# Retention block on one core: contiguous column copies of q and k, and two unread dense matmuls per chunk

**Profiler page.** How to read it: one execution, slowest core, us unless ns; L and a number is a source line. 1 busy time by engine, 2 the same in 40 slices (tenths; PEclk the granted TensorE clock), 3 DMA queues, 4 the chain that set the end, 5 groups by cost and what they waited for, 6 DMA issues and landing times.

```text
span 4060.9 us, 142357 instructions
## 1 busy us (share of the span) xinstructions
PE 3850.9 (95%) x61812; PEld 3624.1 (89%) x61812; DVE 2462.6 (61%) x7599; ACT 2005.1 (49%) x4114; POOL 1814.7 (45%) x1462
## 2 busy tenths in 40 slices
PE   7999999999999999999999899999999989999899
PEld 6888988889888998889988799987999879998799
DVE  4566655666555765557655676556765567555665
ACT  4525665256652566425664256642566425663255
POOL 1117831278212782227722277222772227722277
PEclk9969999699995999959998699985999869998799
DMA  3322223222232222322223222322223222232221
GB/s 101 96 82 66 81 77 97 80 70 75 83 95 78 69 76 89 91 78 72 71 89 92 79 70 71 96 86 75 72 69 99 85 74 75 74 97 82 72 76 58
DMA packets 436589, 326.80 MB, mean 80 GB/s; under 512 B 24576, under 2 KB 435456, under 8 KB 435968
## 3 DMA queue, kind: packets, MB, share of 16 engines
q1 hardware_dynamic: 435968, 317.70, 26.1%
HBM read 212.75 MB, written 104.86 MB: 78 GB/s over the span
## 4 chain that ended last, share of the span: by engine, by line
PE 87%; DVE 6%; ACT 3%; POOL 1%; issue 1%; DMA 1%; SPq 0%; ACTq 0%; DVEq 0%
PE ps L489 40%; PE ps L508 16%; PE ps L585 15%; PE ps L521 12%; PE ps L481 4%; DVE probs L841 3%; DMA v_chunk<-v_rows 1%; ACT img L732 1%; DVE h_t L830 1%; POOL act_t L441 1%; ACT act_t L736 0%; ACT img L678 0%; ACT shared L689 0%; ACT h_t L650 0%; DVE bn L764 0%
## 5 line engine op out<-in xcount | busy, mean ns | idle before, releaser
L841 DVE TENSOR_TENSOR probs<-ps,decay 80x800 f32<-80x800 f32 x1024 | 966.8, 978 | 442.5 <-PE ps L508 441.4
L508 PE MATMUL ps<-img 32*80 32x80 f32 x20480 | 694.6, 290 | 61.7 <-DVE probs L841 37.1
L508 PEld LDWEIGHTS ps<-img 32*80 32x80 f32 x20480 | 600.7, 191 | 155.1 <-issue 57.1
L407 POOL TENSOR_TENSOR shared<-shared,v_bias 128x512 f32<-128x512 f32 x200 | 257.9, 1290 | 1010.9 <-ACT shared L689 1010.9
L441 POOL TENSOR_TENSOR act_t<-img,act_t 128x512 fp32r<-128x512 f32 x400 | 517.4, 1294 | 404.8 <-ACT act_t L736 385.8
L732 ACT ACTIVATE img<-ps,up_bias 128x256 f32<-128x256 f32 x800 | 332.2, 466 | 659.4 <-PE ps L489 659.4
L489 PE MATMUL ps<-h_t,w_qkv 128*128 128x256 f32 x4800 | 649.8, 289 | 3.2 <-ACT img L678 2.5
L585 PE MATMUL ps<-w_down,act_t 128*128 128x256 f32 x4800 | 624.3, 286 | 28.9 <-POOL act_t L441 21.0
L521 PE MATMUL ps<-probs,v_chunk 80*32 80x80 f32 x20480 | 617.9, 284 | 22.2 <-DMA v_chunk<-v_rows 14.6
L585 PEld LDWEIGHTS ps<-w_down,act_t 128*128 128x128 f32 x4800 | 586.1, 191 | 42.8 <-ACT img L732 24.5
L830 DVE TENSOR_TENSOR h_t<-ps,h_t 128x512 fp32r<-128x512 f32 x400 | 276.4, 691 | 563.0 <-ACT h_t L650 562.2
(11 more groups left out here) (66 smaller groups left out, 4011.3 us busy)
## 6 DMA issues: line engine op xcount, KB each, us to landing
v_chunk<-v_rows SPq DMA_DIRECT2D x512, 200.0 KB, 2.8
img<-in_x SPq DMA_DIRECT2D x232, 256.0 KB, 2.8
v_rows<-shared SPq DMA_DIRECT2D x200, 256.0 KB, 2.2
out<-img SPq DMA_DIRECT2D x200, 256.0 KB, 2.2
shared<-in_x SPq DMA_DIRECT2D x168, 256.0 KB, 2.9
img<-in_L_conv_ffn_w SPq DMA_DIRECT2D x2, 512.0 KB, 8.2
img<-in_L_conv_qkv_w SPq DMA_DIRECT2D x1, 768.0 KB, 6.5
img<-in_L_conv_proj_w SPq DMA_DIRECT2D x1, 256.0 KB, 7.0
```

The costliest lines, as they stand in the source:

```text
L407: return pool.tensor_tensor(dst, src, row[:, :].unsqueeze(1).broadcast_to([P, T, C]), ALU.add)
L508: last = pe.matmul(pairs[pair_slot(i, e // PAIR)][:, e % PAIR, l * W:(l + 1) * W], k[rows, l], q[rows, l], start=True, stop=True, skip_gro ...
L841: dve.tensor_tensor(probs[:, i % 2, heads].rearrange("p e (l n) -> p e l n", l=LINES), pairs[pair_slot(i, j)][:, :, 0:CH].rearrange("p e ( ...
```

**Timings so far.**

| | before |
|---|---|
| median of 3 runs | 4072.4 us (4054.12 to 4083.09) |
| profiled execution, own time | 4062.97 us |
| span of its trace | 4060.9 us |
| TensorE matmul busy (PE) | 3850.9 us, 95% |
| TensorE weight load busy (PEld) | 3624.1 us, 89% |
| VectorE busy (DVE) | 2462.6 us, 61% |
| ScalarE busy (ACT) | 2005.1 us, 49% |
| GpSimd busy (POOL) | 1814.7 us, 45% |
| granted clock by 40 slices of the span, in tenths | `9969999699995999959998699985999869998799` |
| share of the chain that ended last | PE 87%, DVE 6%, ACT 3%, POOL 1% |

**Task.**

```python
h = layer_norm(x, ln1_g, ln1_b)
q, k, v = jnp.split(h @ qkv_w + qkv_b, 3, axis=-1)      # heads: [B, n, H, W, 32]
qk_h = jnp.einsum('bnhwc,bnHwc->bnhHw', q, k) * decay_h[None, :, :, :, None]
out_h = jnp.einsum('bnhHw,bnHwc->bnhwc', qk_h, v)
qk_w = jnp.einsum('bnhwc,bnhWc->bnhwW', q, k) * decay_w[None, :, None, :, :]
out_w = jnp.einsum('bnhwW,bnhWc->bnhwc', qk_w, v)
x = x + ((out_h + out_w) * 0.5 @ proj_w + proj_b) * gamma
h = layer_norm(x, ln2_g, ln2_b)
out = x + gelu(h @ ffn_w1 + ffn_b1) @ ffn_w2 + ffn_b2
```

**Modification.** For every column chunk (16 to 47) the 5 columns of q and of k are first copied into `cols`, a double buffer that lies in the memory of `h_t`, which the middle stage does not use. ScalarE and GpSimd make the copies: for chunks 16 to 31 ScalarE copies k, and q of every third chunk, and GpSimd q of the others; for chunks 32 to 47 GpSimd copies q, and k of the even ones, and ScalarE k of the odd ones. The copy of chunk i+1 waits for the scores of chunk i-1, and comes on its engine ahead of the store or the addition of chunk i-1. The scores then read `cols`. Besides, ahead of TensorE's wait for the products in `values`, chunks 12 to 47 get two matmuls of 128 x 128 by 256 columns from `w_up` into the bank that the values then overwrite.

```diff
+    IDLE_WORK = 2
     BETWEEN = list(range(RING_FIRST, LAST_PASS)) + BEFORE_C
+    ON_ACT, ON_POOL = "scalar", "gpsimd"
+    COPIES = {i: (ON_ACT if i % 3 == 2 else ON_POOL, ON_ACT) if i < 2 * CHUNKS else
+              (ON_POOL, ON_ACT if i % 2 else ON_POOL) for i in range(FIRST_COL, LAST_PASS)}
...
+        cols = nc.alloc_sbuf_tensor_at("cols", [P, 2, 2, CH], F32, offset=nc.sbuf_base - 4 * KC * STRIP * 4)
...
+        def columns_free(eng, b, i):
+            eng.wait_ge(qkv_taken, taken_no(b, STRIPS, 0))
+            if i >= FIRST_COL + 2:
+                eng.wait_ge(scores_done, chunk_no(b, i - 2) + 1)
...  (GpSimd)
+            def copy_columns(b, i):
+                for j, who in enumerate(COPIES.get(i, ())):
+                    if who == ON_POOL:
+                        columns_free(pool, b, i)
+                        pool.tensor_copy(by_line(cols[:, i % 2, j]), lines((q_img, k_img)[j], i)).then_inc(copied[ON_POOL], 1)
...
-                for i in BETWEEN[:-1]:
-                    add_direction(b, i)
+                for i in BETWEEN:
+                    copy_columns(b, i + 1)
+                    if i > RING_FIRST:
+                        add_direction(b, i - 1)
...  (TensorE, scores)
                 q, k = lines(q_img, i), lines(k_img, i)
+                if i in COPIES:
+                    for engine in sorted(set(COPIES[i])):
+                        pe.wait_ge(copied[engine], copies_to(b, i, engine))
+                    q, k = by_line(cols[:, i % 2, 0]), by_line(cols[:, i % 2, 1])
...  (TensorE, values)
                     pe.wait_ge(o_taken, chunk_no(b, i) - (1 if RING_FIRST < i <= LAST_PASS else 0))
+                if RING_FIRST <= i < LAST_PASS:
+                    for _ in range(IDLE_WORK):
+                        pe.matmul(o_bank(i)[:, 0:C], w_up[:, 0, 0, 0:P], w_up[:, 0, 1, 0:C],
+                                  start=True, stop=True, skip_group_check=True)
                 pe.wait_ge(probs_done, (chunk_no(b, i) + 1) * 2)
...  (ScalarE)
+            def copy_columns(b, i):
+                for j, who in enumerate(COPIES.get(i, ())):
+                    if who == ON_ACT:
+                        columns_free(act, b, i)
+                        act.activation(by_line(cols[:, i % 2, j]), lines((q_img, k_img)[j], i),
+                                       ACT.Copy).then_inc(copied[ON_ACT], 1)
...
-                for i in BETWEEN[:-1]:
-                    store(b, i)
+                for i in BETWEEN:
+                    copy_columns(b, i + 1)
+                    if i > RING_FIRST or PENDING:
+                        store(b, i - 1)
```

More of the change, by code:

```diff
@@ L183, in build @@
         scores_done, probs_done = sem("scores_done"), sem("probs_done")
+        copied = {ON_ACT: sem("act_copied"), ON_POOL: sem("pool_copied")}
         pv_done, o_taken, o_summed = sem("pv_done"), sem("o_taken"), sem("o_summed")
@@ L290, in build, with copies_to @@
         raw_qk_bias, raw_up_bias = staging(P, 2 * KC), staging(P, KF)
+        def copies_to(b, i, engine):
+            return b * sum(who.count(engine) for who in COPIES.values()) \
+                + sum(who.count(engine) for e, who in COPIES.items() if e <= i)
+        def columns_free(eng, b, i):
+            eng.wait_ge(qkv_taken, taken_no(b, STRIPS, 0))
+            if i >= FIRST_COL + 2:
+                eng.wait_ge(scores_done, chunk_no(b, i - 2) + 1)
         def last_stage(b, more, a_slot, c_slot):
```

**Estimate beforehand.** TensorE and the chain scores, first product, next scores were taken to bound the middle stage. Column chunks save 184 us, neighbouring row chunks some 25 us: 4072 - 209 = 3863 us, predicted as 3865 us, range 3800 to 4040 us.

**Effect.** Run time went up by 0.95%.

The changed kernel takes 4109.1 us (median of 4 runs, 4091.8 to 4124.3) against 4073.9 us before: a ratio of 1.0095 with a 95% interval of 1.0066 to 1.0124. It is slower by about 1%, where 5% faster was forecast.

The account below looks back on a forecast made before the run.

Parts of the forecast that it names:

- the dense pair adds 0.25 us: Middle stage, TensorE: two dense matmuls add 0.25 us a chunk, fitting into the 1.10 us that TensorE waits there.
- At half clock TensorE was full: Middle stage before the change: TensorE busy throughout at half clock, 3.03 us a chunk; at full clock it waits for VectorE.
- denser scores plus dense work hold the clock up: Middle stage: the clock, at 0.50 for most of it, should stay up; chunk from 2.97 us to 2.25 us in the mean.
- the copies keep step: Column chunks: copies of 0.5 to 0.8 us each keep pace; 2.35 us for chunks 16 to 31, 2.15 us for 32 to 47.
- GpSimd's load: Chunks 16 to 31: GpSimd holds nearly 2 us of work a chunk, in the order store, addition, copy, scores.
- The sum: Column chunks: 2.25 us in the mean, saving 0.72 us x 32 chunks x 8 images = 184 us.
- The way to the other side: Middle stage: low clock, useless copies, matmuls add 0.5 us over some 24 of 36 chunks; about 4165 us; slower had chance 0.14.

**Why the prediction was wrong.**

The main cause of the loss is the pair of dense matmuls that nobody reads, in the company of the copies. With the pair taken out and the copies kept, the kernel took 3999.2 us, 1.6% less than before (ratio 0.9836, 0.9803 to 0.9869), where the full change took 4109.1 us: the pair costs about 110 us. Most of that comes at an equal clock: of two executions at nearly the same granted clock, the one without the pair took 4004.8 us (0.931) and the one with it 4091.8 us (0.932). It costs 0.73 us of a half-clock chunk, 3.79 us against 3.06 us in chunks 16 to 31. And it does not hold the clock up, as it does once the clock has risen in the kernel without the copies: with the copies TensorE has gaps, and the clock falls behind them.

**That the dense pair adds 0.25 us: mis-sized.** The figure came from dense matmuls in a long run of their own kind. Between two groups of thin matmuls the pair took 0.43 us at full and 0.73 us at half clock, from its start to that of the values. At full clock, with strided reads and the pair alone, the chunk grew only from 2.77 to 2.85 us. With the copies, full-clock chunks took 2.74 us with the pair against 2.50 us without it in chunks 16 to 31, and 2.49 against 2.39 us in chunks 32 to 47, so it was not free there. At half clock TensorE was full, as the prediction itself said, and the whole 0.73 us came on top.

**That denser scores plus dense work hold the clock up: this is the step that failed.** Half clock went from 0.78 of the time of chunks 12 to 47 to 0.53, not to nearly nothing. Each part lifts the clock alone: half clock fell to 0.39 with the copies alone and to 0.37 with the pair alone (one profiled execution each). Together they gave no more than that. With the pair alone the clock never fell among the column chunks once it had risen. In the changed kernel it fell 15 times there, each time in or at most 2.2 us behind a gap of 0.9 to 2.1 us from one matmul's start to the next. Not every gap did it: of the 18 of over 1.2 us at full clock 14 had a fall within 6 us, of the 30 of 0.6 to 1.2 us only 6. The copies alone had 19 such falls. That gaps are enough, where the pair is the only dense work, was shown by putting one into the kernel with the pair alone: behind a wait of 1.9 us the clock fell in 11 of 11 cases, behind 1.1 us in 4 of 6. The Trainium skill says in "TensorE: Matmul & The Clock Gate", section "What's actually happening", that the low clock is the default state and activity releases it. The records of this stage have these two states, 0.50 and 1.00, and agree in that the clock falls behind gaps; but they also have stretches of 20 us in the kernel before in which TensorE was busy throughout and the clock stayed at 0.50.

**That the copies keep step, at 2.35 us a chunk for chunks 16 to 31 and 2.15 us for 32 to 47: right for single chunks, wrong in the mean.** Undisturbed chunks took 2.15 us. But full-clock chunks took 2.74 us in the mean for chunks 16 to 31 and 2.49 us for 32 to 47, 2.62 us over both. One reason was foreseen, GpSimd's load: a copy takes it 0.88 us, where 0.5 to 0.8 us had been estimated, and TensorE waited 12.4 us for GpSimd's copies in all. The other was not: TensorE, as far as the traces show, ran ahead of the loads of its own instructions. At 2.15 us a chunk it wants 76 instructions a us, and the loads at full clock brought an estimated 63. It stopped 36 times inside a group, 33 us in all. With the value products of column chunks cut to two lines of five, and so 48 instructions fewer a chunk, 7 of these pauses were left and full-clock chunks 32 to 47 took 2.07 us.

**The sum.** The forecast for the column chunks was 2.25 us x 256 = 576 us; they took 804.2 us. Of the 228 us between, (2.62 - 2.25) x 256 = 95 us come from the dearer full-clock chunk, and the other 133 us from chunks wholly or partly at half clock. The pair is not all of it: with the pair taken out the kernel was still 134 us above the forecast of 3865 us.

**The way to the other side** was named: the clock stays low, the copies bring nothing and the pair adds 0.5 us to a full TensorE, 4165 us. Half of that happened, with a larger price for a chunk and a shorter time at half clock, and it gave the sign of the result. What was wrong was the chance given to it.

What stays open: which gap, of how much idle time and with how much work around it, lets the clock fall. It also fell in the kernel before, where no distance between the starts of two matmuls just before it was over 0.53 us, and with eight dense matmuls in place of two it held although 20 gaps there were longer than 0.6 us. What lifts the clock in the copies' company, the shorter chunk or something else, is open too. A kernel with the copies and the pair but without any gap was not tried. The 110 us are settled by taking the pair out; its parts, the price of a chunk and the falls, are read from one execution of each kernel.

**What to carry to other kernels.**

Work that nobody reads, put in to hold a clock, is paid at the low clock whenever it fails: price it there, with the matmuls that surround it, and take a trace with each part alone before trusting the two together. A faster stage also brings new limits into view, here late copies and pauses in the midst of TensorE's work, and the gaps that they leave can undo the condition on which the gain rests.

**What the hardware showed that was not expected.**

- TensorE's instructions come in loads of about 252 matmuls and weight loads; at full clock four intervals gave 3.97 us each, an estimated 63 a us. Where a chunk wanted 76 a us, there were pauses in the middle of a group, up to 2.1 us from one matmul's start to the next, that the profile puts down to "issue"; with 48 instructions fewer a chunk 7 of 36 were left.
- Strided scores take the same time at either clock (1.66 and 1.68 us); contiguous ones take 0.96 and 1.64 us. So copying q and k into contiguous buffers brought next to nothing at half clock: a chunk of 3.06 us with the copies alone, 3.10 us before.
- The clock does not rise at the same place each time: with the dense pair alone it rose at chunk 15 in one image and only at chunk 33 in another, though all images have the same work, and then stayed up through the column chunks.
